# Memory scores over 128 rows with half-zero query blocks, and spreading products over 64 rows in quarters through the turning banks

## The edit

Memory scores (`fill_pk`) contract all 128 rows: the query block of a head has its 64 rows filled and the other 64 zero, while `kT` holds two heads. These blocks are made a row later (step "qT", apart from "pkq"). The build comes in four quarters per head instead of two halves; each quarter is 4 groups times 2 row halves of 64 rows, 128 columns wide, and goes through two of the three turning banks instead of the four score banks. VectorE's one-hot factors are made in four quarters too, and the steps are placed anew in the slots.

```diff
-HALF = 8
+PARTS = 4
+PART = TOPK // PARTS
...
-                            t % TOPK == np.arange(TOPK), t // TOPK % 2 * CHUNKS, np.tile(np.arange(P), (P, 1))],
+                            t % TOPK == np.arange(TOPK), t // TOPK % 4 == np.arange(4), np.tile(np.arange(P), (P, 1))],
...
-        ([("top", r + 1, 0), ("top", r + 1, 1), ("lows", r, 0), ("hot", r, 0, 0)], [("mixT", r - 1, 4)]),
-        ([("top", r + 1, 2), ("top", r + 1, 3), ("band", r - 1, 5), ("build", r, 0, 0)], [("mix", r - 1, 5)]),
-        ([("next", r + 1, 0), ("next", r + 1, 1), ("next", r + 1, 2), ("hot", r, 0, 1)], [("mixT", r - 1, 5), ("wo", r - 2)]),
-        ([("next", r + 1, 3), ("cand", r + 1), ("store", r - 2), ("band", r, 0), ("build", r, 0, 1)],
-         [("turnv", r - 1), ("q", r + 3), ("mix", r, 0)]),
-        ([("rot", r + 3), ("second", r + 1, 0)], [("apply", r, 0), ("mixT", r, 0)]),
-        ([("second", r + 1, 1), ("soft", r + 1), ("lows", r, 1), ("hot", r, 1, 0), ("band", r, 1)], [("wout", r + 2), ("mix", r, 1)]),
-        ([("ln", r + 2), ("build", r, 1, 0)], [("mixT", r, 1)]),
-        ([("pick", r + 1, 0), ("hot", r, 1, 1), ("band", r, 2)], [("xT", r + 2), ("mix", r, 2)]),
-        ([("pick", r + 1, 1), ("build", r, 1, 1)], [("qT", r + 2), ("mixT", r, 2)]),
-        ([("sim", r + 2), ("pick", r + 1, 2), ("band", r, 3)], [("apply", r, 1), ("mix", r, 3)]),
-        ([("pick", r + 1, 3), ("weigh", r + 1)], [("mixT", r, 3)]),
-        ([("band", r, 4)], [("index", r + 1), ("mix", r, 4)]),
+        ([("band", r - 1, 5), ("top", r + 1, 0), ("top", r + 1, 1), ("lows", r, 0), ("hot", r, 0, 0)],
+         [("mixT", r - 1, 4), ("build", r, 0, 0)]),
+        ([("top", r + 1, 2), ("top", r + 1, 3), ("hot", r, 0, 1)], [("build", r, 0, 1), ("mix", r - 1, 5)]),
+        ([("band", r, 0), ("next", r + 1, 0), ("next", r + 1, 1), ("next", r + 1, 2), ("hot", r, 0, 2)],
+         [("mixT", r - 1, 5), ("build", r, 0, 2), ("wo", r - 2)]),
+        ([("next", r + 1, 3), ("cand", r + 1), ("store", r - 2), ("hot", r, 0, 3)],
+         [("turnv", r - 1), ("q", r + 3), ("build", r, 0, 3), ("mix", r, 0)]),
+        ([("rot", r + 3), ("band", r, 1), ("second", r + 1, 0)], [("apply", r, 0), ("mixT", r, 0)]),
+        ([("second", r + 1, 1), ("soft", r + 1), ("lows", r, 1), ("hot", r, 1, 0)], [("wout", r + 2), ("build", r, 1, 0), ("mix", r, 1)]),
+        ([("band", r, 2), ("ln", r + 2), ("hot", r, 1, 1)], [("mixT", r, 1), ("build", r, 1, 1)]),
+        ([("pick", r + 1, 0), ("hot", r, 1, 2)], [("xT", r + 2), ("build", r, 1, 2), ("mix", r, 2)]),
+        ([("band", r, 3), ("pick", r + 1, 1), ("hot", r, 1, 3)], [("pkq", r + 2), ("mixT", r, 2), ("build", r, 1, 3)]),
+        ([("sim", r + 2), ("pick", r + 1, 2)], [("apply", r, 1), ("mix", r, 3)]),
+        ([("band", r, 4), ("pick", r + 1, 3), ("weigh", r + 1)], [("mixT", r, 3), ("qT", r)]),
+        ([], [("index", r + 1), ("mix", r, 4)]),
...
-            elif kind in ("sim", "build"):
+            elif kind == "sim":
                 scores(step, [0, 1, 2, 3])
                 for bank in range(4):
                     self.total["act"] += 1
                     s_last[bank] = ("act", self.total["act"])
                 self.exp[step] = self.total["act"]
                 at = 0
-            elif kind == "qT":
-                turned(step)
-                turned(("pkT", step[1]))
-            elif kind in ("q", "wo", "wout", "xT", "index", "turnv", "mix", "mixT", "apply"):
+            elif kind == "build":
+                for i in range(2):
+                    turned(step + (i,))
+            elif kind in ("q", "qT", "pkq", "wo", "wout", "xT", "index", "turnv", "mix", "mixT", "apply"):
...
-        low = union[:, 13056:14080].rearrange("p (g l) -> p g l", g=HALF)
+        low = union[:, 13056:13568].rearrange("p (g l) -> p g l", g=PART)
+        high = union[:, 13568:14080].rearrange("p (g a c) -> p g a c", g=PART, a=4)
+        same = union[:, 14080:14208].rearrange("p (g c) -> p g c", g=PART)
...
-        x2T = sb("x2T", [D, P])
+        x2T = [sb("x2T", [D, P]), wk2, affine[0:D]]
...
-        q2T = [sb(f"q2T{i}", [P, 4, P]) for i in range(4)]
+        q2T = [sb(f"q2T{i}", [P, H2, P]) for i in range(2)]
...
                 def fill_pk(u):
                     _, t, h = u
-                    p0 = (h % 2) * DH2
                     if h == 0:
                         copied(("mixT", t, GROUPS - 1))
                     for (n, bank, last), g in zip(plan.s[u], blocks_of(u)):
                         score_bank((n, bank, last))
                         c, w = g * BANK, columns_of(u, g)
-                        pe.matmul(S_ps[:, bank * BANK:bank * BANK + w], q2T[t % 4][p0:p0 + DH2, h // 2, :],
-                                  kT[p0:p0 + DH2, h // 2, c:c + w], start=True, stop=True).then_inc(scores_ready, 1)
+                        pe.matmul(S_ps[:, bank * BANK:bank * BANK + w], q2T[t % 2][:, h, :], kT[:, h // 2, c:c + w],
+                                  start=True, stop=True).then_inc(scores_ready, 1)
...
-                def both_queries(t):
+                def both_queries(key, w):
+                    t = key[1]
                     copied(("xT", t))
-                    for use, w in ((("qT", t), wqf), (("pkT", t), wpk)):
-                        bank = turned_bank(use)
-                        for q in range(4):
-                            last = pe.matmul(bank[:, q * P:(q + 1) * P], w[:, q * P:(q + 1) * P], x2T[:],
-                                             start=True, stop=True)
-                        last.then_inc(turned, 1)
+                    bank = turned_bank(key)
+                    stand(pe)
+                    for q in range(4):
+                        last = pe.matmul(bank[:, q * P:(q + 1) * P], w[:, q * P:(q + 1) * P], x2T[t % 3][:], start=True, stop=True)
+                    last.then_inc(turned, 1)
+
+                def memory_queries(t):
+                    both_queries(("pkq", t), wpk)
+
+                def attention_queries(t):
+                    both_queries(("qT", t), wqf)
...
-                def build(t, e, half):
-
-                    pe.wait_ge(hot_ready, b * (NT * ND * 2) + (t * ND + e) * 2 + half + 1)
-                    uses = plan.s[("build", t, e, half)]
-                    for use in uses:
-                        score_bank(use)
+                def build(t, e, k):
+
+                    pe.wait_ge(hot_ready, b * (NT * ND * PARTS) + (t * ND + e) * PARTS + k + 1)
+                    banks = [turned_bank(("build", t, e, k, i)) for i in range(2)]
                     stand(pe)
-                    for g in range(HALF):
-                        for i, (_, bank, _) in enumerate(uses):
-                            r = slice(i * 32, (i + 1) * 32)
-                            c = bank * BANK + g * 2 * CHUNKS
-                            last = pe.matmul(S_ps[:, c:c + 2 * CHUNKS], low[r, g, :], high[r, g, :], start=True, stop=True)
-                            if g == HALF - 1:
-                                last.then_inc(scores_ready, 1)
+                    for g in range(PART):
+                        for i in range(2):
+                            r = slice(i * D, (i + 1) * D)
+                            last = pe.matmul(banks[i][:, g * P:(g + 1) * P], low[r, g, :], high[r, g].rearrange("p a c -> p (a c)"),
+                                             start=True, stop=True)
+                            if g == PART - 1:
+                                last.then_inc(turned, 1)
 
                 def apply(t, e):
 
                     n = t * ND + e
-                    pe.wait_ge(freed["act"], at("act", plan.exp[("build", t, e, 1)]))
+                    copied(("build", t, e, PARTS - 1, 1))
...
-                def keep_build(t, e, half):
-                    to = spread[:].rearrange("p c (i a h g) -> p i c a h g", i=4, a=2, h=2)
-                    for i, (n, bank, _) in enumerate(plan.s[("build", t, e, half)]):
-                        act.wait_ge(scores_ready, at("s", n + 1))
-                        act.activation(to[:, i, :, :, half, :],
-                                       S_ps[:, bank * BANK:(bank + 1) * BANK].rearrange("p (g a c) -> p c a g", g=HALF, a=2),
-                                       ACT.Copy).then_inc(freed["act"], 1)
+                def keep_build(t, e, k):
+                    to = spread[:].rearrange("p c (i a k g) -> p i k c a g", i=2, a=4, k=PARTS)
+                    for i in range(2):
+                        act.activation(to[:, i, k], bank_of(("build", t, e, k, i)).rearrange("p (g a c) -> p c a g", g=PART, a=4),
+                                       ACT.Copy).then_inc(turned_kept, 1)
...
-                        copy_bank(step, q2T[t % 4][:].rearrange("p a b -> p (a b)"), scale=DH2 ** -0.5)
-                        copy_bank(("pkT", t), pkT.rearrange("p a b -> p (a b)"))
+                        bank = bank_of(step).rearrange("p (a t) -> p a t", a=4)
```

(75 more changed lines are left out.)

## The program it belongs to

```python
q = (x @ Wq).reshape(b, n, HEADS, DIM) * DIM ** (-0.5)
kv_scores, indices = _pk(x, Wq_pk, pk_keys)       # 16 weights and table indices a token and head
k = jnp.einsum('bnhk,bnhkd->bnhd', kv_scores, keys_table[ind])
v = jnp.einsum('bnhk,bnhkd->bnhd', kv_scores, values_table[ind])
sim = jnp.einsum('bihd,bjhd->bhij', q, k)
attn = jax.nn.softmax(where(causal, sim, neg), axis=-1)
out = jnp.einsum('bhij,bjhd->bhid', attn, v)
```

## Baseline

| what | before |
|---|---|
| median time | 7009.57 us |
| profiled execution: time, span | 7011.23 us, 7009.5 us |
| mean granted clock of TensorE | 0.775 |
| busy: PE, PEld | 79%, 60% |
| busy: DVE, ACT, POOL | 66%, 39%, 63% |
| chain that ended last | PE 52%, DVE 21%, DVEq 8%, issue 8%, ACT 8% |
| PE idle before L728, released by ACT L835 | 323.6 us |
| PE idle before L759, released by DVE L1108 | 244.1 us |

### One profiled run, no edit

The page is one execution under the profiler, slowest core; times in us unless marked ns, Lnnn a source line. Parts: engine busy times, 40 slices in busy tenths (PEclk is TensorE's granted clock), DMA queues, the critical chain, the costliest instruction groups (busy, mean ns, idle before and its releaser), DMA issues.

```text
span 7009.5 us, 159247 instructions
## 1 busy us (share of the span) xinstructions
PE 5562.0 (79%) x51944; PEld 4185.1 (60%) x51944; DVE 4601.8 (66%) x16763; ACT 2741.3 (39%) x8003; POOL 4410.4 (63%) x4629
## 2 busy tenths in 40 slices
PE   4556787888888777888888778788888788888877
PEld 1245666666665665666666566666666566666655
DVE  1267777666765776766677677676666677776752
ACT  0033333444443334444444333444444434344434
POOL 0017777666665777666666677766666577766674
PEclk8667777878888777777788777777878877777778
DMA  5203332223222332322322233232322233323231
GB/s 109 60 10 89 90 91 83 81 73 89 81 72 67 88 90 79 87 83 73 81 79 79 74 91 90 76 87 75 82 72 80 71 90 91 88 75 86 72 86 45
DMA packets 298050, 554.57 MB, mean 79 GB/s; under 512 B 115572, under 2 KB 119668, under 8 KB 296692
## 3 DMA queue, kind: packets, MB, share of 16 engines
q0 software_dynamic: 149024, 308.58, 16.9%
q1 hardware_dynamic: 148214, 235.64, 11.0%
HBM read 535.73 MB, written 8.13 MB: 78 GB/s over the span
## 4 chain that ended last, share of the span: by engine, by line
PE 52%; DVE 21%; DVEq 8%; issue 8%; ACT 8%; POOL 2%; DMA 1%; SPq 0%; ACTq 0%; POOLq 0%
PE ps L615 10%; PE ps L741 10%; PE ps L728 6%; PE ps L626 6%; PE ps L642 4%; PE ps L604 4%; ACT union L835 4%; PE ps L759 2%; DVE rowpart L1071 2%; DVEq L1074 2%; PE ps L682 2%; ACT spread L874 2%; POOL union L501 2%; DVEq L1242 2%; PE ps L528 2%
## 5 line engine op out<-in xcount | busy, mean ns | idle before, releaser
L501 POOL DMA_INDIRECT union<-in_kv,index x4608 | 4396.7, 954 | 2209.0 <-issue 1616.4
L843 ACT ACTIVATE union<-ps 128x512 f32<-128x512 f32 (+3 forms) x1344 | 695.5, 552 | 1504.0 <-PE ps L626 1494.7
L835 ACT ACTIVATE union<-ps,rowmax 128x512 f32<-128x512 f32 (+3 forms) x1344 | 848.0, 643 | 838.3 <-DVE rowmax L1075 579.1
L615 PE MATMUL ps<-kT,q2T 64*128 64x512 f32 (+3 forms) x1536 | 882.1, 708 | 247.7 <-DVE scratch_v L1036 116.6
L626 PEld LDWEIGHTS ps<-ident,union 128*128 128x128 f32 x4800 | 673.0, 168 | 550.5 <-issue 549.1
L626 PE MATMUL ps<-ident,union 128*128 128x128 f32 x4800 | 821.6, 327 | 72.9 <-ACT union L835 42.8
L1071 DVE TENSOR_REDUCE rowpart<-ps 128x1 f32<-128x512 f32 (+3 forms) x1216 | 742.3, 645 | 168.4 <-PE ps L615 112.1
L728 PE MATMUL ps<-union 32*128 32x64 f32 x12288 | 572.1, 357 | 324.8 <-ACT union L835 323.6
L741 PEld LDWEIGHTS ps<-spread,union 128*128 128x128 f32 x6144 | 795.7, 215 | 1.9 <-issue 1.7
L741 PE MATMUL ps<-spread,union 128*128 128x128 f32 x6144 | 796.3, 297 | 0.2
L728 PEld LDWEIGHTS ps<-union 32*128 32x128 f32 x12288 | 543.0, 266 | 372.5 <-issue 372.3
(11 more groups left out here) (163 smaller groups left out, 7082.7 us busy)
## 6 DMA issues: line engine op xcount, KB each, us to landing
union<-in_kvd SPq DMA_DIRECT2D x768, 256.0 KB
union<-in_kv,index POOLq DMA_INDIRECT x4608
union<-in_x SPq DMA_DIRECT2D x4, 2048.0 KB, 13.0
union<-in_x SPq DMA_DIRECT2D x4, 1920.0 KB, 21.7
rot<-in_c_rot SPq DMA_DIRECT2D x48, 128.0 KB
xt<-xT_scratch SPq DMA_DIRECT2D x48, 32.2 KB
h_scratch<-kT POOLq DMA_DIRECT2D x4, 384.0 KB, 12.7
xT_scratch<-kT POOLq DMA_DIRECT2D x4, 384.0 KB, 3.5
```

Source lines behind the costliest of these rows:

```text
L501: pool.indirect_dma_start(rows[n % RING][:, s, :], None, a["kv"], bass.IndirectOffsetOnAxis(index[t % 2][:, at:at + 1], 0),).then_inc(gath ...
L615: pe.matmul(S_ps[:, bank * BANK:bank * BANK + w], q2T[t % 4][p0:p0 + DH2, h // 2, :], kT[p0:p0 + DH2, h // 2, c:c + w], start=True, stop=T ...
L835: act.activation(probs[i][:, g * BANK:g * BANK + w], S_ps[:, bank * BANK:bank * BANK + w], ACT.Exp, bias=rowmax[:, i:i + 1], accum_out=tot ...
L843: act.activation(probsT[:, g * BANK:g * BANK + w], bank[:, 0:w], ACT.Copy).then_inc(turned_kept, 1)
```

## Measured

Change in run time: -3.3%.

The kernel after takes 6783.52 us (median of 4 runs, 6776.92 to 6787.44) against 7014.23 us for the kernel before in the same comparison. The ratio is 0.9671, 95% interval 0.9655 to 0.9688: 3.3% faster. The forecast was 6770 us, with a range of 6580 to 6990.

The account below looks back on a forecast made before the run. No single engine but a ring through the score banks bounds build slots; some 12 us a row gained, less 4.6 for VectorE and about 2.4 for turning-bank waits, leaves 5 us in 48 rows, 240 us: 6770 us, range 6580 to 6990.

Parts of the forecast that it names:

- a looser chain: Build and memory slots: shorter waits once the build leaves the score banks, at most 7.4 us a row plus about 2.
- a steadier clock: TensorE over a whole row: a clock that falls less often was to give 3 us a row.
- Scores over 128 rows stream the same columns and cost nothing.: Memory scores on TensorE: contracting 128 rows streams the same columns, so it was priced at zero.
- The ring through the score banks: Relative heads' build slots: scores, maximum, exponential, build, copy, next scores; freeing the build returns at most 7.4 us a row.
- its followers: Gains added to the ring's 7.4 us: about 2 us from memory slots, 3 us from the clock, some 12 a row.
- VectorE's 4.6 us a row for quarters: VectorE's one-hot factors: 5.2 us a head before, 7.5 in quarters, so 4.6 us a row more for two heads.
- The quarter's cost on TensorE: Build products, twice as wide over half as many row groups: about the same 4.0 us a head, up to 7.4 without overlap.
- The other side: Turning banks: late ScalarE copies stall TensorE 2 us in each of 8 build slots, about 7420 us; slower had chance 0.13.

## Review

### Why the time was forecast right and the reason was wrong

**The main cause.** The kernel got faster because the memory scores now span all 128 rows of TensorE, and this brings its granted clock back to 2.4 GHz sooner after each wait. With that half of the change alone (true half-zero query blocks, made a row later, everything else as before) the kernel took 6719.83 us against 7017.02, 297 us less, at a clock of 0.822 instead of 0.775. In the kernel before, contracting 128 rows instead of 64, with no other edit, gave 6737.8 us against 7012.45 (each score then sums two heads, over the same columns); in the kernel after, going back to 64 rows gave 6889.69 us, 106 us more. The whole change took 6783.52 us, so the rest of it costs 64 us on top of the scores.

**Why the time came out right.** That was luck. The forecast added 12 us a row of gains from a looser chain and a steadier clock, took off costs, and came to 240 us in 48 rows; 231 us were measured. It priced the 128-row scores at zero, and they alone are worth 297 us, while the rest, which was to bring the 240 us, costs 64 us on top of them. The two errors nearly cancel.

**How it works, in rows.** Contracting more rows costs nothing at one clock. The same blocks of a memory unit take 2.41 us over 64 rows before and 2.42 us over 128 rows after:

```profile
3507.46 2.41 PE L615 MATMUL ps<-kT,q2T 64*128 64x256 f32 x6
```

```profile
3457.52 2.42 PE L619 MATMUL ps<-kT,q2T 128*128 128x256 f32 x6
```

The rows matter when the clock is low. These are three windows of the kernel before: one that ends with a wait of TensorE, one with the scores over 64 rows behind it, and one with the transposes that follow (window, us, busy us and records of PE, PEld, DVE, ACT and POOL, granted clock, DMA share, GB/s):

```profile
3607.00:3612.30 5.30, 2.78 (x40) 2.43 (x41) 4.85 (x23) 2.89 (x10) 4.05 (x5) 0.97 0.20 53
...
3616.60:3621.70 5.10, 5.05 (x7) 1.89 (x7) 2.06 (x5) 1.47 (x4) 3.88 (x5) 0.50 0.24 58
3621.70:3624.50 2.80, 2.80 (x15) 2.80 (x15) 0.85 (x2) 1.20 (x3) 1.88 (x2) 0.50 0.18 47
```

And the two that answer to the last two, in the kernel with only the half about the scores (half-zero blocks over 128 rows):

```profile
3481.80:3486.80 5.00, 4.99 (x7) 2.19 (x8) 3.44 (x7) 1.43 (x3) 3.90 (x4) 0.50 0.24 59
3486.80:3488.60 1.80, 1.80 (x14) 1.80 (x13) 0.85 (x2) 0.84 (x2) 1.21 (x2) 0.74 0.14 36
```

TensorE is busy 5.05 of 5.10 us with 64-row scores and the clock stays at 0.50 through the 2.80 us of transposes behind them. Busy 4.99 of 5.00 us with 128-row scores, it has the full level back during the transposes, which take 1.80 us. The kernel before had been low for longer when these scores began, since the build ahead of them. The next memory scores in the same two traces have no build ahead, and the same wait in both kernels (2.67 and 2.66 us). There the 64-row scores and the transposes behind them ran at 0.50 and 0.50. With 128 rows the scores ran at 0.60, the clock falling within their first microsecond, and the transposes at 1.00.

The whole execution says the same without a choice of places: the transposes behind the scores fell from 821.6 to 703.1 us when only the rows of the scores changed, and the relative heads' scores stayed at 631.4 and 629.1 us.

The Trainium skill, page "TensorE: Matmul & The Clock Gate", Part 1, says of the clock that "the default state is throttled, and activity releases the throttle". These traces agree in that the clock stands at 0.97 up to the end of the 2.41 us wait and at 0.50 behind it; that equally busy products over 64 and over 128 rows release it at different moments is what the measurements add.

**"Scores over 128 rows stream the same columns and cost nothing."** This step failed. As a duration at one clock it was right, but it priced the part at zero, and this part alone gives more than the whole change (297 us, where the whole took off 231). The forecast had seen the clock's size (64 records of the build in 2.01 us or in 3.49) and tied it to waits alone. The hint was in the trace of before: stretches in which TensorE hardly waited and still ran at half the clock, in work mostly of 32 and 64 rows. In this window it is busy 8.75 of 9.20 us at 0.50, and the next, the table's products over 128 rows, brings it up:

```profile
5613.20:5622.40 9.20, 8.75 (x57) 7.11 (x58) 6.35 (x7) 5.19 (x17) 6.89 (x8) 0.50 0.21 52
5622.40:5631.30 8.90, 8.90 (x65) 8.82 (x64) 8.38 (x12) 0.73 (x3) 6.77 (x8) 0.80 0.62 191
```

**The ring through the score banks, 7.4 us a row and 12 us with its followers.** The forecast held that the build, the copy and the next scores wait for one another, and that taking the build out of the score banks gives 7.4 us of VectorE's idle time a row back. This step failed. VectorE's wait for the relative scores did fall, from 463.9 to 273.5 us, which is 4.0 us a row. The wait of the build for the exponential did vanish, but waits of the same size stand elsewhere: after, the build waits 344.8 us for VectorE's factors and some 350 us more for ScalarE's copies, and the value products wait 218.8 us in all where they waited 52.8. With the 128-row scores in place, the rest of the change took 35 us off TensorE's busy time (5189.1 to 5154.3) and added 102 us to its idle time (6712.6 - 5189.1 = 1523.5, to 1625.2). With 64-row scores the rest pays: 7012.45 to 6889.69 us, 123 us, and even there not by shorter waits. TensorE's idle time rose by 50 us (1447.5 to 1497.3); its busy time fell by 155 us (5562.0 to 5407.3), with a clock of 0.812 instead of 0.775. That is 3.2 us a row, so the 3 us a row that the forecast gave to a steadier clock fits this run; it is the 9 us a row from shorter waits that did not come. That the rest pays with 64 rows and costs with 128 fits both halves winning back the same low-clock stretches, which can be won only once; no run follows single stretches through.

**VectorE's 4.6 us a row for quarters.** The term was right: 7.3 us a head measured, 7.5 forecast. VectorE's busy time rose by 127 us, less than 4.6 x 48 = 221. Overlapping operations count once in the busy time and one old copy fell away; whether that is the whole difference wasn't looked into. How much of the 64 us it makes wasn't measured either.

**The quarter's cost on TensorE.** It was forecast at 4.0 us a head and measured at 4.64 us at the full clock, well under the 7.4 us that the forecast gave for products that don't overlap.

**The other side.** The stall at the turning banks, told as the way to a slower kernel (ScalarE copies a quarter only after the next exponential), is real, but much smaller than the 16 us a row that it was given: the value products wait for these copies 86 times, 186.7 us in all, about 4 us a row. In one slot the 3.38 us for a copy stand right behind 4.01 us for the factors. This is part of what the second half pays. With 64-row scores the gains of that half outweigh its costs by 123 us; with 128-row scores the costs outweigh the gains by 64 us.

**The bands.** The forecast gave no price to moving six small VectorE steps of a row about a slot earlier; they prepare the weights with which TensorE mixes the gathered rows. Alone on the kernel before it cost 67 us, with 128-row scores 81 us, and in the kernel after about 20 us (6762.31 us with them back). In the first of these the wait of the mix for the band went away (244.1 us before), and the build's wait for the exponential grew from 323.6 to 589.4 us. TensorE's idle time stayed nearly even for it (1447.5 and 1457.4 us), and the loss is in its busy time, 61 us more at a clock of 0.770: the waits stand at other places and more work runs at the low level. With 128-row scores idle time rose too, by 47 us, and busy time by 31 us. Why the build's waits grew by as much as the others fell wasn't isolated.

**What stays open.** The 42 us between the first half alone and the kernel after with the old places of the bands is the quarter build as a whole. Its shape, its turning banks and its slots weren't separated. With the bands at their new places it shows no such loss: 128-row scores with the new places but the old build took 6819.15 us, the kernel after 6783.52 us, 36 us less, of which some 18 us may belong to its other query steps. So the price of the quarter build hangs on where the bands stand. And that the rows of a product matter for the clock is shown; by what the chip measures them is not.

### What to carry to other kernels

Where TensorE waits often for a few microseconds, ask of each stage not only how long its products are but over how many rows they run. Padding a 64-row contraction to 128 rows with zeros costs no column, and here it took 4.2% off the kernel by bringing the clock back sooner. Parts of a change that act on the same thing don't add: the 128-row scores were worth 297 us without the rest of the change and 106 us with it. Before building a schedule around a wait, run the one-line part of a change alone: here it gave more than the whole. A forecast that hits the time says little of its terms until they are run apart. A wait that a reordering removes has to be looked for at the next step of the same chain, because the end moves only if the last arrival does: here TensorE's idle time rose by 178 us although the wait that was aimed at was gone.

### What the runs showed of the hardware that was not expected

- TensorE's clock comes back differently after equally busy work: 64-row scores (busy 5.05 of 5.10 us) left the following transposes at 0.50, and 128-row scores (4.99 of 5.00 us) brought it back during them (0.74 over that window).
- Rows of zeros count: with half-zero blocks 6719.83 us (ratio 0.9576), with dense ones 6737.8 us (ratio 0.9607). In the kernel after, with the same half-zero blocks, leaving the zero rows out of the product cost 106 us.
- Products mostly over 32 and 64 rows ran for 8.75 busy microseconds out of 9.20 at the low level without lifting it.
- Two row groups of 64 rows with 128 columns overlap: 8 products take 1.16 us, 0.145 us each, against 7.40 / 32 = 0.231 us for a product over all rows.
